# A graph network's routed layers: the two one-hot tables of a group signalled by one semaphore or by two

**Trace summary.** One profiled execution on the slowest core, in us unless ns is written; L12 is line 12 of the kernel. 1 busy time (PEld: TensorE's weight loads), 2 busy tenths in 40 slices (PEclk: granted clock), 3 DMA queues, 4 the chain that ended last, 5 costly groups with the idle time before them and its releaser, 6 DMA issues.

```text
span 6723.9 us, 192278 instructions
## 1 busy us (share of the span) xinstructions
PE 5360.0 (80%) x58014; PEld 3170.6 (47%) x58014; DVE 4667.0 (69%) x8821; ACT 3278.4 (49%) x9852; POOL 4483.9 (67%) x4738
## 2 busy tenths in 40 slices
PE   5777878787776766667666664899999958999998
PEld 3444444444444333333333333455555534555555
DVE  7777777777775444444444453698889936889898
ACT  5666666666662222222222225566665455666653
POOL 5777777777776777777777762366667623666676
PEclk9888888878887677777777765799999958999999
DMA  3111111111112111111111115566664354666643
GB/s 110 26 26 26 26 26 26 26 26 26 26 26 63 26 26 26 26 26 26 26 26 26 26 37 163 136 155 156 156 156 115 79 152 133 156 156 155 157 110 93
DMA packets 451065, 502.58 MB, mean 75 GB/s; under 512 B 119417, under 2 KB 370297, under 8 KB 450489
## 3 DMA queue, kind: packets, MB, share of 16 engines
q0 software_dynamic: 150912, 154.84, 13.9%
q1 hardware_dynamic: 212280, 231.30, 12.3%
q10 hardware_dynamic: 87808, 115.66, 5.3%
HBM read 366.17 MB, written 139.11 MB: 75 GB/s over the span
## 4 chain that ended last, share of the span: by engine, by line
POOL 40%; PE 28%; issue 20%; DVE 5%; DVEq 2%; ACT 2%; ACTq 1%; POOLq 1%; DMA 0%; PEldq 0%; SPq 0%
POOL rows L450 40%; PE A L1023 6%; PE A L1004 5%; PE ZY L810 4%; PE A L1008 3%; PE G L868 3%; PE F L820 3%; PE ZY L868 3%; DVEq L1263 2%; ACT wide L584 2%; DVE T L1457 1%; ACTq L590 1%; PE A L801 1%; DVE H L1267 1%; PE F L781 1%
## 5 line engine op out<-in xcount | busy, mean ns | idle before, releaser
L450 POOL DMA_INDIRECT rows<-table,index x3168 | 2992.0, 944 | 972.9 <-issue 961.4
L801 PE MATMUL A<-T,rows 128*64 128x360 f32 (+1 forms) x6336 | 1690.5, 620 | 830.8 <-DMA rows<-table,index 802.8
L461 POOL DMA_INDIRECT rows_p<-table,index_p x1536 | 1448.9, 943 | 1095.4 <-ACT index_p L735 774.2
L539 ACT ACTIVATE A_sb<-A 128x360 f32<-128x360 f32 (+1 forms) x1568 | 706.0, 450 | 1381.5 <-PE A L801 1177.1
L1253 DVE TENSOR_TENSOR T<-N,coef 128x1440 f32<-128x1440 f32 (+1 forms) x784 | 1295.9, 1653 | 81.9
L1453 DVE TENSOR_TENSOR T<-C,slots_raw 98x1280 bf16<-98x1280 f32 x768 | 1145.6, 1492 | 110.0 <-PE A L1023 108.1
L1242 DVE TENSOR_TENSOR N<-N,rel 128x160 f32<-128x160 f32 (+1 forms) x784 | 260.1, 332 | 1229.9 <-PE A L801 1216.0
L801 PEld LDWEIGHTS A<-T,rows 128*64 128x64 f32 x6336 | 410.1, 167 | 1319.0 <-DMA rows<-table,index 849.4
L810 PEld LDWEIGHTS ZY<-wide,A_sb 128*40 128x40 f32 x14112 | 730.9, 169 | 241.5 <-issue 228.1
L545 ACT ACTIVATE Z_sb<-ZY 104x64 f32<-104x64 f32 x784 | 173.4, 221 | 1164.8 <-PE ZY L810 1141.1
L810 PE MATMUL ZY<-wide,A_sb 128*40 128x64 f32 x14112 | 733.7, 286 | 0.6 <-ACT A_sb L539 0.6
(11 more groups left out here) (167 smaller groups left out, 6323.1 us busy)
## 6 DMA issues: line engine op xcount, KB each, us to landing
y<-wide ACTq DMA_DIRECT2D x784, 144.0 KB
wide<-y SPq DMA_DIRECT2D x768, 147.0 KB
wide<-loc SPq DMA_DIRECT2D x784, 96.0 KB
rows<-table,index POOLq DMA_INDIRECT x3168
rows_p<-table,index_p POOLq DMA_INDIRECT x1536
table<-H SPq DMA_DIRECT2D x16, 640.0 KB, 4.0
H<-x SPq DMA_DIRECT2D x2, 3136.0 KB, 10.8
table<-x SPq DMA_DIRECT2D x4, 960.0 KB, 11.0
```

Of the source, the lines that this page charges most:

```text
L450: eng.indirect_dma_start(rows[:, place, t, :], None, table[l], bass.IndirectOffsetOnAxis(ap=index[:, place, t:t + 1], axis=0),).then_inc(s ...
L461: eng.indirect_dma_start(rows_p[:, place, t, :], None, table[l], bass.IndirectOffsetOnAxis(ap=index_p[:, place, t:t + 1], axis=0),).then_i ...
L539: eng.activation(at[0:height, :, :], A[par][0:height, 0:ks * WINDOW].rearrange("p (k n) -> p k n", n=WINDOW), ACT.Copy)\
L801: return eng.matmul(A[par][half * D:(half + 1) * D, 0:LAYER_K[l] * WINDOW], rows_t, T[:, par, t, 0:LAYER_K[l] * WINDOW], start=(t < 2), st ...
```

**Starting point.**

| what | value |
| --- | --- |
| time, median of 3 runs | 6724.72 us (6723.64 to 6729.82) |
| profiled execution: own time, span | 6725.59 us, 6723.9 us |
| feeding, layer 2, 4300 to 4700 us: TensorE busy, VectorE busy, granted clock | 400.00 us, 359.65 us, 1.00 |
| feeding, layer 3, 6000 to 6400 us: TensorE busy, VectorE busy, granted clock | 400.00 us, 359.58 us, 1.00 |
| last stretch, 6400 to 6724 us: TensorE busy, VectorE busy | 297.11 us, 293.40 us |
| TensorE idle before the slot products (L1004, 3072 of them) | 37.0 us in all, of which for the spill one-hots (L1457) 23.5 us, 28 times |
| TensorE idle before the spill products (L1023, 3072 of them) | 0.0 us |
| register step in VectorE's queue at L1453, median | 72 ns |

**Reference program.**

```python
h = relu(layernorm(x))
x = x + spline_net(h, edges, edge_attr)           # layers 0, 1: B[:, k] * (x_src @ W[k]), 9 k
h = relu(layernorm(x))
# layers 2, 3: relational layers
agg = segment_sum((h @ W[r])[edge_type, src], dst)
return x + (agg + h @ root + bias, twice, a relu between)
```

**Modification.** The slot one-hots keep the semaphore `s_T`, which now goes up when they alone are done. The spill one-hots raise a new semaphore, `s_T_spill`. TensorE waits for `s_T` ahead of a group's slot products, as before, and for `s_T_spill` ahead of its spill products, beside the wait for the gathered rows. The operations and their order on each engine stay as they were.

```diff
+        s_T_spill = sem("s_T_spill")
...
                             eng.wait_ge(s_rows_p[place], g0 * (16 * SPILL // UNROLL)
                                         + (16 * SPILL + r * MAIN_TRIPS * 16 * SPILL))
+                            eng.wait_ge(s_T_spill, g0 + (place + r * ROUTED + 1))
                             for u in range(SPILL):
                                 last = eng.matmul(at[u * D:(u + 1) * D, 0:REL_W], rows_p[:, place, u, :],
                                                   TP[:, par, u, :], start=False, stop=True, skip_group_check=True)
...
-                                              .unsqueeze(2).to_broadcast([BLOCKS, SLOTS, REL_W]), ALU.is_equal)
+                                              .unsqueeze(2).to_broadcast([BLOCKS, SLOTS, REL_W]), ALU.is_equal)\
+                               .then_inc(s_T, 1)
                             eng.tensor_tensor(TP[:, par, :, :],
...
-                               .then_inc(s_T, 1)
+                               .then_inc(s_T_spill, 1)
```

**Forecast.** The prediction took TensorE to bound the fed groups and VectorE the others, with no gain in either; layer ends (1.0 us) and starts (0.7 us), two layers, gave about 3.4 us, hence 6722 us, range 6712 to 6738.

**Effect.** Run time stayed within half a per cent, down by 0.16%.

| | median of runs | range | runs |
| --- | --- | --- | --- |
| before | 6728.34 us | 6723.64 to 6731.18 | 19 |
| with the change | 6715.68 us | 6713.40 to 6721.95 | 19 |

The ratio is 0.9984, 95% interval 0.9977 to 0.9991: about 0.16% less time, 12.7 us by the medians. The two profiled executions have spans of 6723.9 and 6712.9 us, 10.9 us apart (6723.85 and 6712.93).

What follows compares the result with a forecast made beforehand.

Steps and rivals of the forecast that it cites:

- The fed stretch gives nothing, because TensorE sets the pace: 280 fed groups per layer: TensorE busy 400.00 of 400 us, VectorE waits for it; an earlier signal releases nobody.
- Without feeding VectorE sets the pace and its waits are hidden: Other 104 groups per layer: 0.4 us idle before 79 slot one-hots, pair about 5.0 us; TensorE's wait hidden, no gain.
- The ends of the layers give 1.0 us each: Last group of layers 2 and 3: slot products under the spill one-hots, spill products about 1.0 us earlier.
- The starts give 0.7 us each: First group of layers 2 and 3: starts some 0.7 us earlier, about one spill one-hot build.
- The added wait costs 40 us, the way to slower: TensorE's queue, 560 fed groups: 72 ns per added test would cost 40 us, 6765 us; slower by over 0.2%: 0.15.

**Why the time fell further than forecast, within the range.**

The forecast was 6722 us, no difference beyond 0.2%; measured were 6715.68 against 6728.34 us, 0.16% less. Range and kind held, the size did not: about 3.4 us were expected (6724.72 less 3.4 is 6721.3, given as 6722), and the medians moved 12.7. The range, 6712 to 6738 us, held because it was wide, 26 us for an expected gain of 3: most of the gain came from two terms that the forecast put at nothing.

The main cause has two parts of about the same size, and both come from slot products that start before the spill one-hots are done. First, in the 104 groups per layer without feeding, VectorE had been held by the end of the spill products, and no longer is: a trip of 8 groups (one pass of the loop) fell from 20.20 to 19.96 us, 5.5 us over both layers. Second, at the start of each layer the first products come 0.7 us earlier, and TensorE's clock rose late in none of the six layer starts that were profiled so, against six of ten without. With the new semaphore tested ahead of the slot products everywhere, the time was 6725.02 us; with the test moved back to the spill products in the first eight groups of each layer alone, it was 6718.97 us.

Point by point:

- **The fed stretch gives nothing, because TensorE sets the pace.** Right. 256 fed groups took 758.27 us before and 758.26 and 758.28 us after, and in 400 us VectorE still sat idle 24.9 us until spill products ended (25.4 us before).
- **Without feeding VectorE sets the pace and its waits are hidden.** This step failed. It rested on idle time, 0.4 us ahead of 79 slot one-hots, and on a sum of VectorE's lengths for a pair of groups, said to be about 5.0 us. The sum does not come out: twice 1492 and 814 ns, two flushes (the additions of a pair's results) of 286 ns and a 0.2 us gap make 5.38 us. The pair took 5.05 us, less than its parts, because the parts overlap in the record; that difference was the sign that idle time is no measure here. With the change it took 4.99 us. Unheld VectorE operations start 0.08 us before the recorded end of the one ahead, so one that is held by up to 0.08 us still shows none. Before, a slot one-hot of every second group started 0.87 to 0.92 us after the start of the spill products that free its buffer, bound to them; with the change 1.5 us or more after. With one semaphore and half of the projection left out ahead of the spill products, the trip fell to 19.97 us as well. The missing term was 0.24 us per trip, 5.5 us over the last 95 groups of both layers. About 0.10 us of it came already when both semaphores were there and the slot products waited for both (20.10 us a trip): there they followed the one-hots by 0.06 us instead of about 0.10, and why is open.
- **The ends of the layers give 1.0 us each.** Right in kind, 0.74 us at the end of the kernel; the stretch from the last group of layer 2 to layer 3 was 0.77 us shorter, but it varied from 241.3 to 243.0 us between the kernels, whatever the test at that end, so no gain is shown there.
- **The starts give 0.7 us each.** The first products did come 0.73 us sooner after the first slot one-hots, and the first 16 groups gained 0.51 us in layer 2 and 3.24 in layer 3. The forecast had no term for the clock: the first groups run at 1.2 GHz, and a late rise costs about 3 us. In the profiles of three kernels with early slot products there no rise was late; in those of five without, six of ten were. Six rises in ten at 3 us, twice, and two starts at 0.5 us make 4.6 us, an estimate; the medians gave 6.1 us when the test was moved back to the spill products in the first eight groups of each layer alone, and a loss of 3.9 us when these groups alone were left out of the change. That an early start makes late rises rarer rests on these times and on 16 profiled starts; what picks the moment of a rise, the traces do not tell. The Trainium skill, "TensorE: Matmul & The Clock Gate", Part 1, says that the throttled level is the default and that activity releases it; the trace agrees: 0.50 at the first products, behind 3.69 us without work, and 1.00 only after a stretch of work.
- **The added wait costs 40 us, the way to slower.** It did not happen: the fed stretch, where TensorE is the limit, is equal to 0.01 us, so the test costs nothing there that shows.

5.5 us without feeding, 4.6 us (the estimate) at the starts and 0.7 us at the end of the kernel make 10.8 of the 12.7 us. The rest is not placed; the interval of the ratio reaches from about 6 to 15 us.

**What to carry to other kernels.**

No idle time between two operations does not say that the engine was free: compare the start of the later one with the end of the earlier, and with the signal it waits for. Where it keeps a fixed distance from that signal, it is bound to it. Add up the lengths, too: if they come to more than the loop takes, the operations overlap, and a wait can hide in the overlap. Two loops of nearly the same length are easily taken for one: here the loop through the signal took 20.20 us, and VectorE alone 19.96. The first work after a pause is worth more than its own length when the clock is low there, so what starts a stage is to be costed by several executions, and not by one.

**What the runs showed of the hardware.**

- VectorE's back-to-back operations overlap in the record by about 0.08 us (spill behind slot one-hots; 0.06 us for slot one-hots behind a flush), with and without a signal at the end of the first; a held operation loses that overlap before it shows idle time. The Trainium skill, "Perfetto Trace Analysis", Optimization Strategy, tells to look for the gaps between slices of the engine that one works on. Here that finds almost nothing: with a hold of 0.24 us per 20.20 us, 0.4 us of idle time stood in 200 us, where about 2.4 us (200 / 20.20 x 0.24) were lost.
- The clock's rise at a layer's start fell 3.5 to 5.4 or 9.9 to 11.4 us after the first products (ten and six of 16 starts), in the same kernel too (47.5 us and 50.1 us for the first 16 groups of layers 2 and 3 before the change).
- The test of a further semaphore in TensorE's queue, 280 times in a stretch where TensorE is the limit, cost nothing that the trace shows.
